# Rows loaded and turned first, GpSimd work regrouped, and a last stage in float32r pairs, in a two-layer decoder step on 8 cores

### Which function is being tuned?

```python
def _L0_xattn_ref(query, key, value, position_ids, src_mask, Wq, Wk, Wv, Wo):   # 32 heads of 128, 8 of keys
    q, k, v = heads(query @ Wq), heads(key @ Wk), heads(value @ Wv)             # keys and values from ctx_4096
    q, k = rope(q, position_ids), rope(k, position_ids)
    scores = where(mask == 0, -1e9, q @ k.T / sqrt(128))
    return (softmax(scores) @ v) @ Wo
def _L0_ffn_ref(x, w_gate, ..., w_down, ...):                                   # rows quantized, 512 -> 256 -> 512
    inter = clip(silu(gate_out) * up_out); return quant(inter) @ w_down.T * scales
def _L1_xattn_ref(latents, context, Wq, Wk, Wv, Wo):                            # 16 heads of 96, 4 of keys
    hidden = concat([context, latents]); ...; return out @ Wo.T
def _L1_ffn_ref(x, gate, kernel, bias, lora_A, lora_B, lora_A_shared, lora_B_shared):
    base_out = x @ kernel + bias
    A_eff, B_eff = gate @ lora_A, gate @ lora_B                                 # sums over 16 adapters, rank 32
    return base_out + B_eff @ (A_eff @ x) + lora_B_shared @ (lora_A_shared @ x)
```

### What was edited?

1. The rows `x` are loaded by ScalarE's queue as its first instruction; the mask's load comes after q0's in SyncE's queue. TensorE turns `x0` and puts in the residual between the four blocks of K0, with short runs of warming matmuls after block 0 and ahead of V0, and takes V0 in one piece; VectorE makes the mask after K0's rotation.
2. o5 and DN change places in the stream; GpSimd scales DN after its last rotation; A's sums come after B's weighing.
3. The last block: KN and `ae` are split into high and low parts in ring slots that are free by then (ScalarE and VectorE, during the second attention), the turned rows into `rows_h` and `rows_l`. The product with `ae` rides in 64 more columns of the left half; its result is copied, turned and copied again, and the adapter's second product goes to banks of its own, so that VectorE adds two parts per half.

```diff
-CHUNKS += [("DN", P, INTER // P, E), ("o5", P, KE, E), ("o6", P, KE, E), ("GU", P, KE, 2 * INTER), ("o7", P, KE, E)]
+CHUNKS += [("o5", P, KE, E), ("DN", P, INTER // P, E), ("o6", P, KE, E), ("GU", P, KE, 2 * INTER), ("o7", P, KE, E)]
...
         def _(sp):
...
-            sp.dma_start(xres[:, :], x).then_inc(s["x_loaded"], 16)
-            for h in range(2):
-                sp.dma_start(mask_raw[64 * h:64 * h + 64, :], mask).then_inc(s["mask_loaded"], 16)
             for name in NAMES[1:]:
                 load_weight(sp, name)
+                if name == "q0":
+                    for h in range(2):
+                        sp.dma_start(mask_raw[64 * h:64 * h + 64, :], mask).then_inc(s["mask_loaded"], 16)
...
         def _(pe):
...
-            pe_heads(pe, "K0", ctx_f)
-            pe_whole(pe, "V0", "V0", ctx_f, (0,))
+            pe_heads(pe, "K0", ctx_f, (0,))
+            pe_warm(pe, WARM_STEP)
+            pe_heads(pe, "K0", ctx_f, (1,))
+            pe_turn_x(pe, "x0", 1)
+            pe_heads(pe, "K0", ctx_f, (2,))
+            pe.wait_ge(s["x_loaded"], 16)
+            pe_residual(pe)
+            pe_heads(pe, "K0", ctx_f, (3,))
             pe.wait_ge(s["rope_loaded"], 16)
             for i in range(2):
                 last = pe.transpose(ps_s[:, i * P:i * P + P], rope[:, i * D0:i * D0 + D0], ident[:, :])
             last.then_inc(s["rope_turned"], 1)
-            pe_turn_x(pe, "x0", 1)
-            pe.wait_ge(s["x_loaded"], 16)
-            pe_residual(pe)
-            pe_whole(pe, "V0", "V0", ctx_f, (1,))
+            pe_warm(pe, WARM_STEP)
+            pe_whole(pe, "V0", "V0", ctx_f)
             x_copied(pe, 1, 1)
             pe_heads(pe, "q0", x_f)
...
+        def pe_kernel_high(pe, m, dst):
+            high, low = kernel_parts(m)
+            pe.wait_ge(s["kernel_lo"], m + 1)
+            for k in range(KE):
+                if k % (KE // 2) == 0:
+                    x_copied(pe, 3, k // (KE // 2))
+                pe.matmul(dst, rows_h[:, k, :], high[:, k, :], start=k == 0, stop=False)
+                pe.matmul(dst, rows_h[:, k, :], low[:, k, :], start=False, stop=False)
+        def pe_kernel_low(pe, m, dst):
+            high, _ = kernel_parts(m)
+            for k in range(KE):
+                pe.wait_ge(s["rows_lo"], 3 + k // (KE // 2))
+                last = pe.matmul(dst, rows_l[:, k, :], high[:, k, :], start=False, stop=k == KE - 1)
+            return last
...
             pe_turn_x(pe, "x3", 3)
-            x_copied(pe, 3, 0)
-            adapt(0)
-            adapt(1)
-            kernel(0, (0, 1))
-            x_copied(pe, 3, 1)
-            adapt(2)
-            adapt(3).then_inc(s["ax"], 1)
-            kernel(0, (2, 3))
-            pe.wait_ge(s["ax_copied"], 1)
-            lora_out(0)
-            pe.wait_ge(s["x_biased"], 1)
-            kernel(1, range(KE))
-            lora_out(1)
+            pe.wait_ge(s["ae_lo"], 1)
+            dst = ps_s[:, 0:E // 2 + 2 * RANK]
+            pe_kernel_high(pe, 0, dst)
+            pe_kernel_low(pe, 0, dst).then_inc(s["y_final"], 1)
+            pe.wait_ge(s["x_biased"], 1)
+            dst = ps_y[:, 0:E // 2]
+            pe_kernel_high(pe, 1, dst)
+            pe.wait_ge(s["ax_copied"], 1)
+            pe.transpose(ps_p[0:2 * RANK, 0:P], ax_rows, ident[:, :]).then_inc(s["ax_turned"], 1)
+            pe_kernel_low(pe, 1, dst).then_inc(s["y_final"], 1)
+            pe.wait_ge(s["ax_copied"], 2)
+            for dst, cc in adapter_parts():
+                pe.matmul(dst, ax[:, :], be[:, cc], start=True, stop=True).then_inc(s["adapted"], 1)
...
         @block.scalar
         def _(act):
+            act.dma_start(xres[:, :], x).then_inc(s["x_loaded"], 16)
+            act_x_copy(act)
             act.wait_ge(s["rope_turned"], 1)
...
             act_attn(act, G0)
+            act_kernel_hi(act, 0)
             act_qT(act, G0 + 3)
             act_pT(act, G0 + 1)
             act_exp(act, G0 + 2)
+            act_kernel_hi(act, 1)
             act_attn(act, G0 + 1)
...
             dve_max(dve, G0 + 2)
+            dve_kernel_lo(dve, 0)
             dve_rinv(dve, G0 + 2)
             dve_max(dve, G0 + 3)
             dve_attn(dve, G0 + 1)
+            dve_kernel_lo(dve, 1)
             dve_rinv(dve, G0 + 3)
             dve_attn(dve, G0 + 2)
+            dve_factor_lo(dve)
...
-            for n, (src, cc) in enumerate(out_parts()):
-                dve.wait_ge(s["y_final"], n + 1)
+            for (src, cc), done in zip(out_parts(), ((s["ax_copied"], 1), (s["y_final"], 2))):
+                dve.wait_ge(*done)
+                dve.scalar_tensor_tensor(xres[:, cc], src, rstd[:, :], xres[:, cc], ALU.mult, ALU.add).then_inc(s["y_added"], 1)
+            for n, (src, cc) in enumerate(adapter_parts()):
+                dve.wait_ge(s["adapted"], n + 1)
+                dve.wait_ge(s["y_added"], n + 1)
                 dve.scalar_tensor_tensor(xres[:, cc], src, rstd[:, :], xres[:, cc], ALU.mult, ALU.add).then_inc(s["out_ready"], 1)
...
         def _(pool):
...
             for i in range(3, G0):
                 pool_rotate(pool, f"q{i}")
                 pool_probs(pool, i - 1)
-                if i == G0 - 2:
-                    for h in range(2):
-                        pool_scale(pool, "DN", h, row["s_down"])
+            for h in range(2):
+                pool_scale(pool, "DN", h, row["s_down"])
             pool_probs(pool, G0 - 1)
...
             for c in range(KE):
                 pool_weigh(pool, "A", c)
-            pool_sum(pool, "A")
-            pool_probs(pool, G0)
             pool_weigh(pool, "B", 0)
             pool_weigh(pool, "B", 1)
-            pool_probs(pool, G0 + 1)
+            pool_probs(pool, G0)
             pool_weigh(pool, "B", 2)
             pool_weigh(pool, "B", 3)
+            pool_probs(pool, G0 + 1)
+            pool_sum(pool, "A")
             pool_probs(pool, G0 + 2)
             pool_probs(pool, G0 + 3)
             pool_sum(pool, "B")
```

More of the change, by code:

```diff
@@ L77 @@
 WHOLE += [f"o{_u}" for _u in range(G0) if _u not in UNITS_SPLIT]
-WHOLE += [f"p{_g}" for _g in range(G1)] + ["KN"]
+WHOLE += [f"p{_g}" for _g in range(G1)]
 KEPT = ["KX", "VX"]
@@ L90 @@
 KEYS_QUERIES = ["K0", "q0", "q1", "q2", "K1"] + [f"q{g}" for g in range(3, G0)]
-PROJ = [n for n in WHOLE if n[0] in "KVq" and n != "KN"] + ["KX", "VX", "KL", "r0", "VL", "r1", "r2", "r3"]
+PROJ = [n for n in WHOLE if n[0] in "KVq"] + ["KX", "VX", "KL", "r0", "VL", "r1", "r2", "r3"]
 TURNS = ["KX", "inter", "x2", "KL", "r0", "r1", "r2", "r3", "x3"]
@@ L201, in build @@
         gs_out = xn[:, E // 2:E]
-        x2_h, x2_l = q_int[:, 0, :, :], q_int[:, 1, :, :]
+        rows_h, rows_l = q_int[:, 0, :, :], q_int[:, 1, :, :]
+        ax_rows = xn[:, 0:2 * RANK]
         centred = sines[:, 1, :]
@@ L290, in out_parts, with adapter_parts, kernel_parts, kernel_place @@
         def out_parts(other=ps_y):
-            n = E // 2 if other is not ps_y else E * 3 // 4
-            return [(ps_s[:, 0:n], slice(0, n)), (other[:, 0:E - n], slice(n, E))]
+            n = E // 2
+            return [(ps_s[:, 0:n], LEFT), (other[:, 0:n], RIGHT)]
+        def adapter_parts():
+            return [(ps_t[:, 0:E // 2], LEFT), (ps_a[:, 0, 0:E // 2], RIGHT)]
+        def kernel_parts(m):
+            n = E // 2 + (2 * RANK if m == 0 else 0)
+            return [t[:, m, 0:KE * n].rearrange("p (k n) -> p k n", k=KE) for t in (ring_h, ring_l)]
+        def kernel_place(eng, m):
+            eng.wait_ge(*used(SPLIT[len(SPLIT) - RING_SLOTS + m]))
         def factor_A():
@@ L330, in _ @@
                 sp.dma_start(raw_view("K0")[:, k, :], w["K0"][:, k, :]).then_inc(k0_loaded[k], 16)
-            sp.dma_start(xres[:, :], x).then_inc(s["x_loaded"], 16)
-            for h in range(2):
-                sp.dma_start(mask_raw[64 * h:64 * h + 64, :], mask).then_inc(s["mask_loaded"], 16)
             for name in NAMES[1:]:
                 load_weight(sp, name)
-                for part in {"q7": ["s_down"], "VX": ["inv_gate", "inv_up", "inv_inter", "s_gate_up"], "p3": ["bias"]}.get(name, []):
+                if name == "q0":
+                    for h in range(2):
+                        sp.dma_start(mask_raw[64 * h:64 * h + 64, :], mask).then_inc(s["mask_loaded"], 16)
+                for part in {"o5": ["s_down"], "VX": ["inv_gate", "inv_up", "inv_inter", "s_gate_up"], "p3": ["bias"]}.get(name, []):
                     at, n = row_at(part)
@@ L371, in pe_split, with pe_heads @@
                 for k in (2 * h, 2 * h + 1):
-                    pe.matmul(proj(job, n), x2_h[:, k, :], wh[:, k, :], start=k == 0, stop=False)
-                    pe.matmul(proj(job, n), x2_h[:, k, :], wl[:, k, :], start=False, stop=False)
+                    pe.matmul(proj(job, n), rows_h[:, k, :], wh[:, k, :], start=k == 0, stop=False)
+                    pe.matmul(proj(job, n), rows_h[:, k, :], wl[:, k, :], start=False, stop=False)
             for h in which:
-                pe.wait_ge(s["x2_lo"], h + 1)
```

(70 more changed lines are left out.)

16 lines of the change are left out of this document (7 added, 9 removed).

### What does the profiler show before the change?

The page is one execution under the profiler, slowest core; times in us unless marked ns, Lnnn a source line. Parts: engine busy times, 40 slices in busy tenths (PEclk is TensorE's granted clock), DMA queues, the critical chain, the costliest instruction groups (busy, mean ns, idle before and its releaser), DMA issues.

```text
span 162.6 us, 2572 instructions; the slowest of 8 cores (160.0 to 162.6 us)
## 1 busy us (share of the span) xinstructions
PE 150.5 (93%) x892; PEld 118.4 (73%) x892; DVE 96.8 (60%) x174; ACT 74.2 (46%) x197; POOL 53.9 (33%) x51
## 2 busy tenths in 40 slices
PE   6964999999999999999989997998997999999894
PEld 6952589998759797979756754865996987653553
DVE  2022505776676777777797998698699652222512
ACT  3000210224473636363698965586488366743000
POOL 2201023341340404047401005003999787190100
PEclk9999699999999999999999999999999999999999
DMA  4999999999999999999989999999817000000001
GB/s 78 181 268 377 177 371 271 335 344 308 350 343 327 325 291 271 346 305 329 303 261 306 277 319 272 340 289 288 302 50 255 4 0 0 4 0 0 0 0 65
DMA packets 13037, 36.30 MB, mean 223 GB/s; under 512 B 2336, under 2 KB 2848, under 8 KB 13024
## 3 DMA queue, kind: packets, MB, share of 16 engines
q1 hardware_dynamic: 12976, 36.00, 71.8%
q0 software_dynamic: 48, 0.13, 0.3%
HBM read 35.87 MB, written 0.26 MB: 222 GB/s over the span
## 4 chain that ended last, share of the span: by engine, by line
PE 63%; issue 13%; DVE 11%; DMA 5%; SPq 3%; ACT 3%; POOL 1%; ACTq 0%; DVEq 0%; POOLq 0%
PE ps_proj L395 20%; PE ps_y L505 7%; DMA raw<-w_V 5%; PE ps_proj L358 5%; PE ps_a L476 4%; PE ps_s L443 4%; PE ps_y L492 2%; DVE ring_l L932 2%; PE ps_p L459 2%; PE ps_y L496 2%; PE ps_y L493 2%; PE ps_s L704 2%; PE ps_y L556 2%; PE ps_proj L372 1%; PE ps_t L406 1%
## 5 line engine op out<-in xcount | busy, mean ns | idle before, releaser
L932 DVE TENSOR_TENSOR ring_l<-raw,ring_h 128x1024 fp32r<-128x1024 f32 (+2 forms) x26 | 30.6, 1204 | 4.1 <-ACT ring_h L734 4.1
L395 PEld LDWEIGHTS ps_proj<-x_f,raw 128*128 128x128 f32 x256 | 29.9, 192 | 1.5 <-issue 1.3
L395 PE MATMUL ps_proj<-x_f,raw 128*128 128x128 f32 x256 | 30.9, 277 | 0.0
L734 ACT ACTIVATE ring_h<-raw 128x1024 fp32r<-128x1024 f32 (+2 forms) x26 | 23.5, 950 | 0.0
L1215 POOL TENSOR_TENSOR qT<-staged,sines 128x512 f32<-128x512 f32 x8 | 10.2, 1281 | 34.6 <-DVE sines L1010 34.6
L773 ACT ACTIVATE sm<-sm,negmax 128x64 f32<-128x64 f32 x32 | 10.7, 336 | 23.3 <-DVE negmax L1030 23.3
L1007 DVE TENSOR_TENSOR staged<-ps_proj,ropeT 128x512 f32<-128x512 f32 x10 | 6.9, 692 | 16.7 <-PE ps_proj L395 12.9
L505 PE MATMUL ps_y<-raw,at 128*128 128x512 f32 x32 | 15.5, 600 | 0.0
L1201 POOL TENSOR_TENSOR rstd<-veps,mhalf 128x1 f32<-128x1 f32 x4 | 2.2, 559 | 38.5 <-DVE veps L960 38.5
L1229 POOL TENSOR_SCALAR raw<-raw,gates 128x512 f32<-128x512 f32 x8 | 14.3, 1802 | 0.0
L1245 POOL TENSOR_TENSOR sm<-sm,rinv 128x256 f32<-128x256 f32 (+1 forms) x12 | 9.0, 754 | 15.0 <-DVE rinv L1035 15.0
(11 more groups left out here) (169 smaller groups left out, 262.7 us busy)
## 6 DMA issues: line engine op xcount, KB each, us to landing
raw<-w_q SPq DMA_DIRECT2D x16, 512.0 KB, 19.6
raw<-w_o SPq DMA_DIRECT2D x16, 512.0 KB, 21.2
raw<-w_r SPq DMA_DIRECT2D x8, 384.0 KB, 14.4
raw<-w_V SPq DMA_DIRECT2D x4, 512.0 KB, 15.6
raw<-w_p SPq DMA_DIRECT2D x4, 512.0 KB, 10.8
raw<-w_K SPq DMA_DIRECT2D x4, 256.0 KB, 6.0
raw<-w_K SPq DMA_DIRECT2D x2, 512.0 KB, 18.3
raw<-w_GU SPq DMA_DIRECT2D x2, 512.0 KB, 20.8
```

The lines of the kernel that those rows point to most:

```text
L395: last = pe.matmul(proj(name)[:, i * P:i * P + P], w_[:, k, i * P:i * P + P], src[:, k, :], start=k == 0 and i == 0, stop=k == KE - 1 and ...
L734: act.activation(half(parts(name)[0], h), half(raw_view(name), h), ACT.Copy).then_inc(s["w_hi"], 1)
L932: return eng.tensor_tensor(dst, src, hi.bitcast(F32), ALU.subtract)
```

### What were the times without the change?

| what | before |
|---|---|
| three timed runs, us | 164.26, 181.12, 181.3 |
| profiled execution, us | 164.35 |
| span of its slowest core (core 5), us | 162.6 |
| spans of all cores, us | 160.0 to 162.6 |
| TensorE busy | 150.5 us (93%) |
| VectorE, ScalarE, GpSimd busy | 96.8 us (60%), 74.2 us (46%), 53.9 us (33%) |
| DMA | 36.30 MB, mean 223 GB/s |

### Did it help?

The edit saved 0.8% of the run time.

| | before | changed |
|---|---|---|
| median of 18 runs, us | 164.88 | 163.34 |
| ratio of the two, 95% interval | | 0.992 (0.988 to 0.996) |
| profiled execution, us | 164.35 | 163.05 |
| spans of the cores, us | 160.0 to 162.6 | 158.5 to 161.3 |

The change makes the kernel 0.8% faster, about 1.3 us, where 4.3 us were forecast. The medians are over all 18 runs of each kernel and differ by 1.5 us, while the ratio leaves out the slow runs: those of 181 us and more, in which a die's granted clock fell to about 0.83 of full speed with either kernel, and with the changed kernel two of 165.1 and 165.2 us.

A forecast was written before the change was run, and what follows sets the result against it. The prediction took TensorE to bound the kernel nearly everywhere and summed 164.3 - 3.3 (start) - 1.3 (end) + 0.3 (splits) + 0 (GpSimd's regrouping, DN's scaling) = 160.0 us, between 157.7 and 162.7.

The forecast's parts named there:

- the start: Kernel start up to q0: turns and residual move into TensorE's waiting gaps, q0 starts near 18.1 us, not 21.38; 3.3 us gained.
- the last block: Kernel's end, from 154.17 us to the last addition's end: 6.4 us becomes 5.1, a gain of 1.3 us.
- its splits: Second attention: splitting KN and the factor costs about 2 us of ScalarE and 3 of VectorE; 0.3 us charged.
- GpSimd's regrouping: GpSimd's reordered work, counted with DN's later scaling: moves work that no chain entry waits for; 0 us.
- DN's later scaling: GpSimd's scaling of DN at a later place: moves work that no chain entry waits for; 0 us.
- The strongest way to the other side: Whole kernel: stream near its limit, q0 and q1 land unchanged, splits delay scores' scaling at 134 us; 4.5 us lost, 164.5 us.
- the 0.5 us of waiting for the rows' low parts: Kernel's end: about 0.5 us of waiting for the turned rows' low parts, counted within the forecast 5.1 us.

### Why was the prediction wrong?

The prediction was 160.0 us, between 157.7 and 162.7: 3.3 us less by the start, 1.3 less by the last block, 0.3 more for its splits, nothing for GpSimd's regrouping. The kernel went from 164.88 to 163.34 us, 0.992 of the time before (0.988 to 0.996). It is faster, as forecast, but by about a third of the 4.3 us. **The main cause: the start brought nothing. What is left is the sum of three others, 1.2 us less by the adapter sums, 1.2 less by the last block and 1.0 more by DN's scaling.**

1. *The start: behind V0's landing only its two halves are left, so q0 starts near 18.1 us in place of 21.38, 3.3 us sooner.* This step failed, in two places. First, 21.38 us (from which the prediction came down to 18.1; its rows, 14.48 + 3.44, give 17.9) was the start of q0 on the slowest core alone, whose clock had fallen to half between 16 and 19 us (granted clock 0.50); on the other seven q0 started between 18.64 and 19.93 us, the median of the eight being 19.07. Over 2 of the 3.3 us were not there to be won on a usual core. The prediction saw the lowered clock and counted it as won, but the fall of the clock comes back in the changed kernel: on cores 3 and 7 its first products on K0 came after 2.1 and 2.4 us of idle time and ran at half the clock, q0 starting at 20.8 and 21.2 us.

   Secondly, V0's landing stopped being what is waited for. It did come sooner, as the prediction allowed for, by 1.3 us (first half at 12.53 us as the median, 13.80 before), but no core waited for it any more. K0's first product starts at 8.29 us in place of 7.50, and between it and V0 stand 6.9 us of TensorE's own work at full clock (four blocks of K0 at 0.89 us each, two runs of four warming matmuls at 0.89 each, turns 0.44, residual 0.86, rope 0.22). Measured it is 7.7 us as the median, for the clock fell on two cores and three others waited 0.4 to 0.7 us for a block of K0 or for the rope rows. So V0 starts at 15.5 us where it had started at 13.85, and q0 at 19.02 us. With the start put back alone, on another chip, q0 started at 18.73 us and the first scores came at 26.6, against 26.7 to 27.2 in three kernels with the new start on that same chip. With the eight warming matmuls left out, V0 started 1.1 us sooner and the first scores 0.6 us sooner as medians, though V0 landed no sooner; yet the time stayed at 162.18 us against 162.27. In the one execution profiled, the slowest core then waited 2.55 us for q0's weights. Without the rows' load K0's first product came 0.5 us sooner.

2. *"GpSimd's regrouping and DN's later scaling move work that no chain entry waits for: 0."* Wrong twice, and by luck the two nearly cancel (1.0 us lost, 1.2 gained). DN's scaling, moved to 79 us, runs beside VectorE's two subtractions for o5, which take 3.75 us in place of 2.35; the last scores' scaling waits for the reciprocal behind them, and the stretch to the second layer norm goes from 15.57 to 16.57 us. With DN's part put back alone it is 15.54. The adapter sums, taken away from the splits of r2 and r3, let three subtractions fall from 5.01 to 3.29 us, and the stretch to the first turned probabilities from 7.74 to 6.52; with the sums put back alone it is 7.75. The chain of waits of the kernel before did hold entries at the first place (start us, length us, what):

```profile
84.00 1.22 DVE ring_l L932
85.22 0.10 DVE rinv L1035
85.31 0.07 issue
85.38 0.61 POOL sm L1245
```

The last of them is GpSimd's own scaling of the scores, and the others are a subtraction of VectorE's and the reciprocal ahead of it; at 121 and 124 us, the second place, ring_l stands in the chain too (0.04 and 0.22 us). What was missed is that GpSimd's work beside the subtractions set their length. The Trainium skill says so in "SBUF — State Buffer", section "SBUF: two separate sides": a VectorE instruction with two SBUF inputs and a GpSimd one that reads SBUF take one pair of ports in turn, whoever starts first holding it for the whole instruction. The traces agree for two-operand operations: a half of the scaling, 1.27 us without a subtraction beside it, took 2.27, and the two subtractions, 1.2 us each, took 1.52 and 2.30. They don't where GpSimd's has one tensor operand: where the scaling was made such an operation, VectorE was back at 2.35 us and GpSimd needed 5.52 us in place of 4.50, so that the stretch only fell to 16.16 us.

3. *The last block: 6.4 us becomes 5.1, with 0.3 charged for the splits.* Right in mechanism and nearly in size. From the first product to the end of the last addition the slowest core needs 5.07 us (153.94 to 159.01). That the sum comes out so well is in part luck: the 0.5 us of waiting for the rows' low parts did not come at all, while the left half's products took 1.99 us for 1.8, the two adapter products 1.04 for 0.9 and the addition 0.48 for 0.35. Counted from x3's turn, 7.28 us became 6.09, a gain of 1.19 where 1.3 was forecast; with the last block put back alone it is 7.28. The 0.3 for the splits was not needed: they take 2.5 us of ScalarE and 2.9 of VectorE, near the 2 and 3 of the prediction, but the second attention from its first turned probabilities to the last layer norm takes 23.05 us with the splits and 23.06 without them.

4. *The strongest way to the other side, a stream at its limit with splits that give the gain back,* held in a small part. q0's weights do bound some cores (waits of 0.6 to 1.0 us on three of eight), as they did before (0.2 to 1.0 us on five of eight); their first half landed at 17.0 us as the median, 17.7 before, so not quite when it did. The splits gave nothing back.

What stays open: how much of K0's lateness the rows' load makes (0.5 to 0.8 us by these profiles), and whether the new start moves the slowest core at all, one way or the other, since the clock falls in either start on none to three or four cores of a run and each variant has one profile. That the three parts behind the start add up to the measured gain (1.0 - 1.2 - 1.2 = -1.4 us, about 1.3 measured) is of stretches; no time of a single part was measured to better than 1 us.

### What carries over to other kernels?

Before a chain's first microseconds are taken as the price of something, look at the same events on the other cores: a slowest core can be slow by an accident (here 2 us of lowered clock) that the change does not touch. When work is moved into waiting time, add up what the engine then has to do from the last event that it truly waits for; if that sum passes the next landing, the landing no longer counts. And when work moves on GpSimd, ask what VectorE does with two SBUF operands at the new place, even if nobody waits for GpSimd: here that was worth 1.0 us in one place and 1.2 in another.

### What did the runs show of the hardware?

- GpSimd's and VectorE's two-operand operations in SBUF slow each other: a subtraction of 128x768 took 0.95 us alone and 1.44 to 2.08 us beside a sum, one scaling of 128x256 0.61 us alone and 1.51 us beside a subtraction, and half of DN's scaling (128x512) 1.27 and 2.27.
- Beside a GpSimd operation with one tensor operand (a weighing of 128x512) it depended on when the subtraction began: 1.33 to 1.38 us if 0.12 to 0.2 us into the weighing (16 cases in the changed kernel), 0.95 to 0.96 if 0.4 us or more into it (40 cases). The weighing itself took 1.56 us alone and up to 2.8 beside subtractions.
- Two idle times of TensorE of like length (2.12 us on core 3, 2.28 us on core 4, both ahead of K0's first block) were followed by a granted clock of half speed in one case and of full speed in the other.
